# Router logits carried as eight extra columns of the value and output projections

## What was changed

The layer norm is a centring and a scaling, and the scaling does not change which logit is largest. The change multiplies the centred router weight into the output weight and the value path: `wv_ext` is the value weight with eight columns of centred router weight, applied to x itself, and `wo_ext` the output weight with eight columns of its product with that weight. Their sum is the logits before scaling. The transposes of the rows, their copy and the router matmuls go. Both biases are put into the banks by matmuls of bfloat16 parts; the value bias was added by VectorE, and ScalarE now copies the values, ahead of the queries' exponential. Mean, variance, root, shift and the rows are moved one turn later, to group `d`; the differences of the logits are scaled by the root before their exponential. Residual and logits of `c` stand ahead of the shift of `d`. The placement moves from `d` to `c`, w13 is rounded one expert per turn over eight turns in place of two over four, the first table's steps are spread over two turns, and the loop over turns 4 to 13 is unrolled. The excerpt leaves out blocks that only move.

```diff
+WIDE = DIM + EXPERTS
+V_BIAS, O_BIAS = range(2)
...
+        v_halves = [B[0][:, 0:2 * WIDE], B[6][:, 0:2 * WIDE]]
+        out_halves = [B[5][:, 0:2 * WIDE], B[7][:, 144:144 + 2 * WIDE]]
...
-                if live(c):
-                    pool.wait_ge(dv_eps, c + 1)
+                if live(d):
+                    pool.wait_ge(dv_eps, d + 1)
+                    if not first(d):
+                        pool.wait_ge(ac_rows, d)
                     nc.gpsimd.tensor_tensor(rstd[:, :], var_eps[:, :], minus_half[:, :], ALU.pow).then_inc(pl_rstd, 1)
-                if live(d):
-                    ready = known(pool, d + 1)
-                    constants_stand(pool)
-                    pool.wait_ge(dv_slot, ready)
-                    pool.wait_ge(dv_pay, ready)
+                    pool.wait_ge(dv_slot, d + 1)
+                    pool.wait_ge(dv_pay, d + 1)
+                    pool.wait_ge(ac_rows, d + 1)
                     for t in range(GT):
...
-                if live(c):
-
-                    act.wait_ge(dv_shift, c + 1)
-                    if not (isinstance(c, int) and c < 2):
-                        act.wait_ge(scattered[par], (c - par) * (8 * GT))
+                if live(d):
+
+                    act.wait_ge(dv_norm, d + 1)
+                    nc.scalar.activation(exp8[:, :, :], gap8_norm[:, :, :], ACT.Exp).then_inc(ac_exp8, 1)
+                    if d >= 2:
+                        act.wait_ge(scattered[1 - par], (d // 2) * (16 * GT))
                     for t in range(GT):
-                        st = nc.scalar.activation(rows_now[:, par, t, 0:DIM], resid[:, t, :], ACT.Identity,
+                        st = nc.scalar.activation(rows_now[:, 1 - par, t, 0:DIM], resid[:, 1 - par, t, :], ACT.Identity,
                                                   bias=shift[:, t:t + 1], scale=rstd[:, t:t + 1])
                     st.then_inc(ac_rows, 1)
                 if live(a):
+                    act.wait_ge(pe_v, a + 1)
+                    if a >= 2:
+                        act.wait_ge(dv_logit, a - 1)
+                    for m, half in enumerate(v_halves):
+                        st = nc.scalar.activation(v_ext[:, par, 2 * m:2 * m + 2, :],
+                                                  half.rearrange("p (t d) -> p t d", t=2), ACT.Copy)
+                    st.then_inc(ac_v, 1)
                     act.wait_ge(pe_fq, a + 1)
...
-                if live(c):
-                    act.wait_ge(pe_x2T, c + 1)
-                    nc.scalar.activation(x2T[:, :, :], B[6][:, :].rearrange("p (t d) -> p t d", t=GT),
-                                         ACT.Copy).then_inc(ac_x2T, 1)
...
-                if live(c):
-                    act.wait_ge(dv_gap, c + 1)
-                    nc.scalar.activation(exp8[:, :, :], gap8[:, :, :], ACT.Exp).then_inc(ac_exp8, 1)
-                if isinstance(i, int) and 0 <= i < 4:
+                if 0 <= i < EXPERTS:
                     act.wait_ge(w13_in, 16)
-                    round_weights(range(i * EXPERTS // 4, (i + 1) * EXPERTS // 4))
+                    round_weights([i])
...
+            def column_halves(lo, hi):
+
+                return [half.rearrange("p (t d) -> p t d", t=2)[:, :, lo:hi] for half in out_halves]
             def turn(i, par):
                 n, a, b, c, d = i + 1, i, i - 1, i - 2, i - 3
+                if live(d):
+                    dve.wait_ge(dv_res, d + 1)
+                    for t in range(GT):
+                        st = nc.vector.bn_stats(stats[:, t, :], resid[:, 1 - par, t, :])
+                    st.then_inc(dv_stat, 1)
+                    constants_stand(dve)
+                    dve.wait_ge(dv_stat, d + 1)
+                    for t in range(GT):
+                        st = nc.vector.bn_aggr(meanvar[:, t, :], stats[:, t, :])
+                    st.then_inc(dv_mv, 1)
+
+                    dve.wait_ge(dv_mv, d + 1)
+                    nc.vector.tensor_scalar(var_eps[:, :], meanvar[:, :, 1], LN_EPS, None,
+                                            ALU.add).then_inc(dv_eps, 1)
+                if live(a):
+
+                    dve.wait_ge(ac_q2, a + 1)
+                    nc.vector.tensor_tensor(q_sq_lo[:, :], q_sq[:, :], q_sq_hi[:, :].bitcast(F32),
+                                            ALU.subtract).then_inc(dv_q2, 1)
...
+                if live(c):
...
+                    if c >= 2:
+                        dve.wait_ge(ac_rows, c - 1)
+                    for m, part in enumerate(column_halves(0, DIM)):
+                        st = nc.vector.tensor_tensor(resid[:, par, 2 * m:2 * m + 2, :], part,
+                                                     x_all[:, c * GT + 2 * m:c * GT + 2 * m + 2, :], ALU.add)
+                    st.then_inc(dv_res, 1)
+                    for m, part in enumerate(column_halves(DIM, WIDE)):
+                        st = nc.vector.tensor_tensor(logit[:, 2 * m:2 * m + 2, :], part,
+                                                     v_ext[:, par, 2 * m:2 * m + 2, DIM:WIDE], ALU.add)
+                    st.then_inc(dv_logit, 1)
+                if live(d):
+                    dve.wait_ge(pl_rstd, d + 1)
+                    nc.vector.scalar_tensor_tensor(shift[:, :], meanvar[:, :, 0], -1.0, rstd[:, :],
+                                                   ALU.mult, ALU.mult).then_inc(dv_shift, 1)
+                    dve.wait_ge(dv_gap, d + 1)
+                    nc.vector.tensor_tensor(gap8_norm[:, :, :], gap8[:, :, :], bc(rstd[:, :], 2, [P, GT, 8]),
+                                            ALU.mult).then_inc(dv_norm, 1)
...
-                    dve.wait_ge(pe_v, a + 1)
-                    nc.vector.tensor_tensor(v_tok[:, :, :], B[0][:, :].rearrange("p (t d) -> p t d", t=GT),
-                                            bc(bv_s[:, :], 1, [P, GT, DIM]), ALU.add).then_inc(dv_v, 1)
...
+                    dve.wait_ge(pe_place, c + 1)
+                    nc.vector.tensor_tensor(
+                        place[:, c + 1:c + 2, :, :].rearrange("p a t e -> p (a t) e"),
+                        B[7][:, 64:64 + (GT + 1) * VISITS * EXPERTS].rearrange("p (t e) -> p t e", t=GT + 1),
+                        place[:, c:c + 1, GT, :].to_broadcast([P, GT + 1, VISITS * EXPERTS]),
+                        ALU.add).then_inc(dv_place, 1)
+                if EARLY_GROUPS + 2 < i < EARLY_GROUPS + 5:
+                    for step in range(2 * (i - EARLY_GROUPS - 3), 2 * (i - EARLY_GROUPS - 2)):
                         table_blocks(0, step)
...
+            dve.wait_ge(pe_fold, 1)
+            nc.vector.tensor_copy(wv_ext[:, DIM:WIDE], B[6][:, 0:EXPERTS])
+            nc.vector.tensor_copy(wo_rows[:, :], B[6][:, P:2 * P])
+            nc.vector.tensor_copy(bo_cols[:, :], B[6][:, 2 * P:3 * P]).then_inc(c_fold, 1)
...
+            nc.vector.tensor_copy(bias_row[0:1, V_BIAS, 0:DIM], bv_s[0:1, :])
+            nc.vector.tensor_copy(bias_row[0:1, O_BIAS, 0:DIM], bo_s[0:1, :])
+            nc.vector.tensor_copy(wv_ext[:, 0:DIM], wvT_s[:, :])
+            nc.vector.tensor_copy(wo_ext[:, 0:DIM], woT_s[:, :])
+            dve.wait_ge(pe_fold, 2)
+            nc.vector.tensor_copy(wo_ext[:, DIM:WIDE], B[6][:, 3 * P:3 * P + EXPERTS])
+            nc.vector.tensor_copy(bias_row[0:1, V_BIAS, DIM:WIDE],
+                                  B[6][0:1, 3 * P + EXPERTS:3 * P + 2 * EXPERTS]).then_inc(c_fold, 1)
+
+            dve.wait_ge(c_fold, 3)
+            nc.vector.tensor_copy(bias_split[0:1, :, :, :], bc(bias_row[0:1, :, :], 2, [1, 2, 2, WIDE])).then_inc(c_fold, 1)
+            dve.wait_ge(c_fold, 4)
+            nc.vector.tensor_tensor(bias_rest[0:1, 0, :, :], bias_row[0:1, :, :], bias_split[0:1, :, 0, :],
+                                    ALU.subtract).then_inc(c_fold, 1)
+            dve.wait_ge(c_fold, 5)
+            nc.vector.tensor_copy(bias_split[32:33, :, :, :], bc(bias_rest[0:1, 0, :, :], 2, [1, 2, 2, WIDE])).then_inc(c_fold, 1)
+            nc.vector.tensor_copy(bias_rest[32:33, 0, :, :], bias_rest[0:1, 0, :, :]).then_inc(c_fold, 1)
+            dve.wait_ge(c_fold, 7)
+            nc.vector.tensor_tensor(bias_rest[32:33, 1, :, :], bias_rest[32:33, 0, :, :], bias_split[32:33, :, 0, :],
+                                    ALU.subtract).then_inc(c_fold, 1)
+            dve.wait_ge(c_fold, 8)
+            nc.vector.tensor_copy(bias_split[64:65, :, :, :], bc(bias_rest[32:33, 1, :, :], 2, [1, 2, 2, WIDE])).then_inc(c_fold, 1)
...
+            def add_bias(half, which):
+                nc.tensor.matmul(half, ones_b[:, :], bias_split[:, which, :, :].rearrange("p t d -> p (t d)"),
+                                 start=True, stop=False, skip_group_check=True)
...
+                if live(c):
+                    pe.wait_ge(ac_attT, c + 1)
+                    if not first(c):
+                        pe.wait_ge(dv_place, c)
+                    for half in out_halves:
+                        add_bias(half, O_BIAS)
+                    for t in range(GT):
```

(198 more changed lines are left out.)

122 lines of the change are left out of this document (36 added, 86 removed).

## The computation

```python
x = L0_attn_x                                   # 32 x 256 tokens of 128 numbers
q, k, v = heads(x @ Wq.T + bq), heads(x @ Wk.T + bk), heads(x @ Wv.T + bv)   # 16 heads of 8
q_, k_ = exp(q / sqrt(8) @ R - |q|**2 / 16), exp(k / sqrt(8) @ R - |k|**2 / 16)
kv = einsum('bhnd,bhne->bhde', k_, v)           # per sequence of 256 tokens and head
out = einsum('bhnd,bhde,bhn->bhne', q_, kv, 1 / (q_.sum(-1) + 1e-8))
x = layernorm(x + merge(out) @ Wo.T + bo)
logits = x @ router_w.T                         # 8 experts
weights, indices = top_k(softmax(logits), 2)    # weights / (their sum + 1e-6)
gate, up = split(x @ w13[e]);  y[e] = (silu(gate) * up) @ w2[e]
x = layernorm(x + sum of the two chosen y[e] * weight)
```

## Baseline

| what | value |
| --- | --- |
| time, median of three runs | 453.49 us (452.97 to 453.87) |
| the profiled execution, and its span | 452.16 us, 450.4 us |
| busy share of the span: PE, DVE, ACT, POOL | 89%, 74%, 62%, 51% |
| granted TensorE clock, 60 to 150 us and 195 to 210 us | 1.00 and 0.51 of full speed |
| turns in 60 to 150 us (32 of L1115's first matmuls, four to a turn) | 8, so 11.25 us each |
| first matmul of the expert stage on the chain | 204.15 us |

### One profiled run, no edit

One profiled execution on the slowest core, in us unless ns is written; L12 is line 12 of the kernel. 1 busy time (PEld: TensorE's weight loads), 2 busy tenths in 40 slices (PEclk: granted clock), 3 DMA queues, 4 the chain that ended last, 5 costly groups with the idle time before them and its releaser, 6 DMA issues.

```text
span 450.4 us, 11058 instructions
## 1 busy us (share of the span) xinstructions
PE 400.6 (89%) x2656; PEld 344.4 (76%) x2656; DVE 331.2 (74%) x1632; ACT 280.8 (62%) x761; POOL 231.2 (51%) x245
## 2 busy tenths in 40 slices
PE   3899989999999998966999999999799999999910
PEld 3677778888888887754788888888588888888800
DVE  4467888888888888954668756656369999999950
ACT  2767667777777776524455555555357787878740
POOL 4010555555555554544666666566403667676772
PEclk9999999999999999965799999999799999999965
DMA  7695111111111110140177555453544444444110
GB/s 277 191 331 132 49 48 49 47 47 47 47 47 47 47 47 26 31 104 25 58 185 207 148 133 146 138 132 111 154 127 111 138 134 135 126 129 126 51 54 7
DMA packets 40796, 47.19 MB, mean 105 GB/s; under 512 B 6499, under 2 KB 36070, under 8 KB 40496
## 3 DMA queue, kind: packets, MB, share of 16 engines
q1 hardware_dynamic: 33104, 28.80, 24.5%
q0 software_dynamic: 7648, 17.85, 11.1%
HBM read 26.18 MB, written 20.84 MB: 104 GB/s over the span
## 4 chain that ended last, share of the span: by engine, by line
PE 70%; DVE 14%; issue 6%; POOL 3%; ACT 3%; DMA 2%; POOLq 0%; DVEq 0%; SPq 0%; ACTq 0%
PE bank L1141 20%; PE bank L1289 12%; PE bank L1115 7%; PE bank L1280 6%; PE bank L1248 3%; PE bank L1132 3%; PE bank L1205 3%; PE bank L1195 3%; PE bank L1184 2%; PE bank L1258 2%; PE bank L1241 2%; POOL upper_rows L532 2%; DVE stats L718 2%; PE bank L1229 1%; PE bank L1213 1%
## 5 line engine op out<-in xcount | busy, mean ns | idle before, releaser
L634 ACT ACTIVATE silu_g<-bank 128x256 f32<-128x256 f32 x140 | 53.8, 384 | 70.6 <-PE bank L1141 70.6
L544 POOL DMA_INDIRECT out<-w_s,to_token x70 | 68.5, 978 | 53.0 <-ACT w_s L647 39.6
L986 DVE TENSOR_TENSOR hidden<-silu_g,bank 128x256 f32<-128x256 f32 x140 | 58.9, 421 | 46.9 <-ACT silu_g L634 43.2
L505 POOL DMA_INDIRECT lower_rows<-rows_now x64 | 68.2, 1065 | 41.1 <-DVE rows_now L785 26.5
L1289 PE MATMUL bank<-w_s,hiddenT 128*128 x560 | 86.1, 277 | 1.2 <-DVE w_s L1001 1.1
L532 POOL DMA_INDIRECT upper_rows<-blk_in x70 | 67.1, 959 | 34.9 <-issue 29.4
L1289 PEld LDWEIGHTS bank<-w_s,hiddenT 128*128 128x128 f32 x560 | 74.0, 193 | 1.6 <-issue 1.6
L1141 PE MATMUL bank<-w_hi,blk_xT_hi 128*128 x140 | 68.6, 490 | 1.4 <-DVE blk_xT_lo L702 1.2
L514 POOL TENSOR_TENSOR rstd<-var_eps,minus_half 128x4 f32<-128x4 f32 x16 | 21.9, 1370 | 82.4 <-DVE var_eps L727 82.4
L1141 PE MATMUL bank<-w_hi,blk_xT_lo 128*128 x140 | 56.8, 406 | 0.0
L638 ACT ACTIVATE hiddenT<-bank 128x256 f32<-128x256 f32 x140 | 55.0, 393 | 2.6 <-PE bank L1280 2.4
(11 more groups left out here) (184 smaller groups left out, 898.0 us busy)
## 6 DMA issues: line engine op xcount, KB each, us to landing
blk_in<-upper_rows SPq DMA_DIRECT2D x70, 130.0 KB, 2.4
blk_in<-lower_rows SPq DMA_DIRECT2D x70, 66.0 KB, 2.7
x_in<-in_x SPq DMA_DIRECT2D x16, 256.0 KB, 2.9
x_all<-in_x SPq DMA_DIRECT2D x16, 256.0 KB, 5.5
w_s<-in_w SPq DMA_DIRECT2D x1, 2048.0 KB, 9.7
upper_rows<-fill_upper SPq DMA_DIRECT2D x13, 130.0 KB, 4.0
upper_rows<-blk_in POOLq DMA_INDIRECT x70, 3.0
out<-w_s,to_token POOLq DMA_INDIRECT x70
```

Of the source, the lines that this page charges most:

```text
L505: pool.indirect_dma_start(out=lower_rows[:, :], out_offset=bass.IndirectOffsetOnAxis(ap=rows_now[:, 1 - par, t, SLOT_NOW:SLOT_NOW + 1].bit ...
L544: pool.indirect_dma_start(out=out_rows_v[:, :], out_offset=bass.IndirectOffsetOnAxis(ap=to_token[:, b:b + 1], axis=0), in_=out_rows[:, b % ...
L634: nc.scalar.activation(silu_g[:, u % 2, :], B[u % 2][:, 0:INNER], ACT.Silu).then_inc(d_silu, 1)
L986: nc.vector.tensor_tensor(hidden[:, u % 2, :], silu_g[:, u % 2, :], B[u % 2][:, INNER:2 * INNER], ALU.mult).then_inc(d_mul, 1)
```

## Forecast, written ahead of the run

TensorE was taken to pace the first stage, busy 29.68 of 30 us. Turns 10.5 us plus drain 4 us less setup 2 us gave 12.5 us saved: 441 us, range 433 to 448.

## On the chip

Run time went down by 2.7%.

The kernel takes 440.66 us (440.01 to 442.17, four runs) against 453.23 us (451.6 to 453.87, four runs) before: a ratio of 0.9733 with a 95% interval of 0.9694 to 0.9772, so 12.6 us faster. The profiled executions differ by 10.8 us of span, 450.4 against 439.6 us. Their ratios are what is compared.

A forecast was written before the change was run, and what follows sets the result against it.

The forecast's parts named there:

- TensorE's columns come off the turn: First stage: work leaving TensorE's queue leaves the turn if no other engine takes over; 1.28 us removed, about 0.8 us net.
- The turn: First-stage turn of 11.25 us: 1.28 - 0.4 - 0.1, about 0.8 us; counted as 0.75 us on 14 turns, 10.5 us.
- The four bias matmuls: First-stage turn on TensorE: two of 272 columns each for output and values, 0.2 us each, 0.8 us, 0.4 us more.
- VectorE should stay just under the new pace: First stage: VectorE, 84% busy, loses the value addition, gains small operations; waits in its order take a little back.
- The drain: End of the first stage: spread table steps, placement moved behind the choice and missing router step return about 4 us.
- the missing router step: Drain: 1.51 us of router matmuls ahead of the last output projection go; part of the 4 us.
- spread table steps: Drain: table steps on VectorE between the last values and TensorE's return are spread; part of the 4 us.
- way to lose: First-stage loop: root behind GpSimd's four scatters, value copies ahead of ScalarE's exponential; 11.6 us turns, near 458 us; slower 0.06.
- Setup: Before the first values: folded weights and a longer chain of bias splits give some 2 us away.

## Looking back

### Why the time came out as predicted, and which steps did not

**The main cause.** The time fell because work left TensorE's queue in the first stage: four transposes of the normalised rows and four eight-column router products per turn. With that work put back as dummies on which nothing waits, the changed kernel took 451.72 us, where the kernel before took 451.92 us in the same session: its ratio to the kernel before rose from 0.9733 to 1.0001, by some 12 us, and a turn without w13's rounding went from 9.9 to 11.2 us. The other explanation, that the gain is the shorter round trip of the rows over TensorE and ScalarE back to VectorE, is excluded as the main one, since the dummies leave that trip as short as the change made it. The claim that TensorE's columns come off the turn was right. That the two times are equal is chance. The change also unrolls the loop over the turns, which alone takes 3.6 us off the kernel before, and it adds bias matmuls, wider products (together 0.2 to 0.35 us a turn, an estimate from the rows) and 1.8 us of setup, which give about as much back.

**Why eight columns are cheap as a tail.** By themselves, eight-column float32 products took 0.79 to 0.84 us for four tiles, nearly as much as 128-column ones (0.89 us). As columns 129 to 136 of products that run anyway they cost 0.02 to 0.04 us. The Trainium skill, "TensorE: Matmul & The Clock Gate", section "LDWEIGHTS (loading the stationary operand)", puts a weight load in ns at its columns divided by 1.2, whatever its rows; for 128 columns that is an estimate of 107 ns. The trace agrees in the pace: the four products of the kernel before are eight records in 0.82 us, 103 ns each, with eight columns that move. It differs in the length of one load, whose own record lasts 192 ns and overlaps the matmuls.

**The turn: 0.75 us a turn and 10.5 us in all predicted, 13.7 us in 15 turns measured.** The predicted sum was 0.8 us of TensorE time per turn, less a little for waits behind VectorE, from turns of 11.25 us, a count over 90 us; from one group's key transposes to the next, most turns before took 11.04 us in the mean. The fair comparison is the kernel before with its loop unrolled, whose turns took 10.70 us: 9.88 us after the change is 0.82 us less. Two terms were nevertheless mis-sized. The four bias matmuls were priced at 0.2 us each by halving a 0.39 us row; they took 0.125 us each, 0.50 us for four, so the biases added 0.1 to 0.3 us a turn and not 0.4 us. And the prediction put the unrolling of the loop at nothing. Unrolling alone took the kernel from 451.92 to 448.29 us, since VectorE stood in the loop's end for some 0.5 us of every second turn; in its trace the same 15 turns, from the first to the last value product, are 2.1 us shorter (166.2 against 168.3 us). Without these 2.1 us the turns gained 11.6 us, close to the 10.5 us. Whether the loop would cost as much in the changed kernel was not run.

**"VectorE should stay just under the new pace": wrong for a third of the turns.** Five of the 15 turns took 10.7 us instead of 9.9 us. In them ScalarE and VectorE round one expert's w13 (0.63 and 0.69 us), and on VectorE that stands ahead of the statistics, GpSimd's root and the shift. With only the four transposes (0.44 us) put back as dummies, these turns stayed at 10.7 us and the clean ones, those without rounding, grew by the full 0.44 us. With the rounding done two experts per turn, the turns after the fourth went to 9.9 us, two earlier ones to 11.2 and 11.3 us, and the kernel took 440.16 us, a ratio of 0.9714 to the kernel before against 0.9733, which does not tell them apart. Its trace was 1.8 us ahead by turn 15 and lost 1.5 us there, where the granted clock fell to 0.50. In the clean turns VectorE is level with TensorE and not under it: the chain spends 6.6 of 9.87 us on VectorE and 1.89 us on TensorE, and TensorE waits there 0.2 us a turn for VectorE, the little that the prediction had allowed for. So TensorE work that is added is paid; whether more of it taken away would still be gained, these runs do not show.

**The drain: 4 us predicted, 0.5 us measured.** Up to the first w13 product it is 2.6 us shorter, to which the missing router step and the spread table steps fit, though neither was tested by itself. Then 2.1 us go back until the first gate of the expert stage. This is the mechanism that the prediction had named as its way to lose, that GpSimd's root stands behind the four scatters of the group before. It does not set the steady turns, but at the end it holds the last rows on ScalarE, and the first gate stands behind those. With the last root issued ahead of the scatters the gate came 1.4 us earlier in the span; that kernel took 439.62 us, a ratio of 0.9737 against 0.9733, so no gain of the whole can be seen. The step that failed here is the size of the drain: the prediction took the root behind the scatters as a danger for the turns, and put it at nothing in the drain.

**Setup: 2 us predicted, 1.8 us measured** (first value product at 16.4 instead of 14.6 us).

**So the total of 441 us came this close to 440.66 us partly by luck, with two errors that cancel**: 3.2 us too little in the turns, 2.1 us of it the loop, and 3.5 us too much in the drain. The expert stage, which the prediction took as unchanged, was 1.6 us longer in the profiled execution, and the two profiled executions are 10.8 us apart where the medians are 12.6 us apart; executions of the kernel before spread by up to 4.8 us in one session (449.36 to 454.18 us). Of the 1.6 us, 0.8 us came between the first 70 blocks and the second, where TensorE waited 3.8 us for gathered rows to land, against 2.7 us before. In the traces of the kernels here that wait goes from 1.2 to 4.0 us, and its cause stays open.

**A condition that the prediction did not see.** It priced the value copies on ScalarE ahead of the exponential as a risk. Their place there is what makes the gain possible. With the copies put behind the exponential the kernel took 456.63 us against 452.38 us for the kernel before in that session: the exponential of the queries waits for the attention product that reads its buffer, the copies wait behind it, and TensorE waits 1.5 us a turn for the copies, which free a bank that it writes next. The Trainium skill, "PSUM — Partial Sum Buffer", section "Engine vs sequencer instructions", says that the queues of ScalarE, VectorE and GpSimd are strict FIFO, first in, first out. Both the 1.5 us here and the root behind the scatters agree with it.

### What to carry to other kernels

A narrow product that can be folded into the columns of wide ones leaves the queue almost whole, here 0.84 us against at most 0.08 us for two tails, if its result is linear in what the wide products already read. Where two engines are nearly equal, look at the turns one by one: the same 0.44 us of added transposes was free in one kind of turn and paid in full in the other, and TensorE's mean busy share of 95% shows neither. Work added as dummies shows that an engine has no room; that it alone sets the pace is read from the chain. When a copy moves to another engine, look at what its new predecessor in that queue waits for, not at the idle time around it.

### What the runs showed that I had not expected

Exchanging two neighbouring blocks of ScalarE, 0.69 us each, made a clean turn 1.6 us longer (11.50 against 9.88 us) and one with rounding 0.8 us, and cost more in all than the change gains: 456.63 us is slower than the kernel before. And the duration of a single matmul on the chain is not what it takes of the queue: the bias of 512 bfloat16 columns stood there with 0.39 us, but the next product started after 0.22 us, and two of 272 columns took 0.25 us. Halving the 0.39 us had put those two at 0.4 us.
